# Ring slots freed by the store's semaphore, edge attributes in step order, one comparison for the one-hot blocks

## The diff under test

Three parts. (1) In the score stages the ring slot is freed by the semaphore of the spill store itself, one for each slot, instead of by SP after it has waited for the store. (2) In `s1`, SP copies the attributes from DRAM to DRAM into step order (`attr_slots`), one copy per step; in `s2` one DMA per set loads the four steps' attributes. (3) In every aggregate stage one VectorE comparison of 128x1024 writes the eight one-hot blocks of a set; before, VectorE copied 8 columns and wrote eight blocks one by one, or six for 8 heads, where GpSimd wrote the other two.

```diff
@@ gather_sets
-                            pool.wait_ge(f, i * (2 * NQ * per) + ((r * NQ + q + 1 - NQ) * per + CR))
+                            if per == 16:
+                                pool.wait_ge(f[q], i * 32 + (16 * r + 16))
+                            else:
+                                pool.wait_ge(f, i * (2 * NQ * per) + ((r * NQ + q + 1 - NQ) * per + CR))
@@ stage_scores, sync
-                                     G[:, q * 8 * width:(q + 1) * 8 * width]).then_inc(spilled, 16)
+                                     G[:, q * 8 * width:(q + 1) * 8 * width]).then_inc(spilled[q], 16)
                         if more >= 2:
                             sp.wait_ge(mt_done, s + (1 + CR))
                             load_dst(*after(i, q, 2))
-                        sp.wait_ge(spilled, s * 16 + 16)
-                        sp.sem_inc(spill_free, 1)
@@ stage_aggregate, sync, edge_w
                                 sp.wait_ge(z_done, s + (1 - NQ + CR))
-                                for u in range(4):
-                                    e = sp.value_load(estep[0:1, bass.ds(s * 4 + u, 1)], min_val=0, max_val=ST - 1)
-                                    sp.dma_start(GE[0:16, (q * 4 + u) * 256:(q * 4 + u + 1) * 256]
-                                                 .rearrange("f (g e) -> f g e", g=2),
-                                                 t["attr_t"][bass.ds(e * 2, 2), :, :].rearrange("g f e -> f g e")
-                                                 ).then_inc(attr_full[q], 16)
+                                sp.dma_start(GE[0:16, q * 1024:(q + 1) * 1024].rearrange("f (g e) -> f g e", g=8),
+                                             attr_slots[bass.ds(s, 1), :, :, :].rearrange("o g f e -> f (o g) e")
+                                             ).then_inc(attr_full[q], 16)
@@ stage_aggregate, gpsimd
                                 pool.wait_ge(sum_done, s * 4 + (4 - 8 + CR))
-                                if heads == 8:
-                                    pool.wait_ge(s_v, s + 1)
-                                    pool.sem_inc(s_dd, 1)
-                                    for k in range(MV, 8):
-                                        ins = nc.gpsimd.tensor_scalar(
-                                            M[q % 2][:, k * P:(k + 1) * P], iota_row[:],
-                                            dcol[:, 8 * q + k:8 * q + k + 1], None, ALU.is_equal)
-                                    ins.then_inc(mp_done, 1)
@@ stage_aggregate, tensor
-                        pe.wait_ge(attr_full[q], i * 64 + 64)
+                        pe.wait_ge(attr_full[q], i * 16 + 16)
...
-                        if heads == 8:
-                            pe.wait_ge(mp_done, s + 1)
@@ stage_aggregate, vector, prepare
                         dve.wait_ge(sum_done, s * 4 + (4 - 8 + CR))
-                        nc.vector.tensor_scalar(dcol[:, 8 * q:8 * q + 8], drel[:, bass.ds(s * 8, 8)], 1.0, None,
-                                                ALU.mult).then_inc(s_v, 1)
-                        dve.wait_ge(s_v, s + 1)
-                        for k in range(MV):
-                            c = 8 * q + k
-                            ins = nc.vector.tensor_scalar(M[q % 2][:, k * P:(k + 1) * P], iota_row[:],
-                                                          dcol[:, c:c + 1], None, ALU.is_equal)
-                        ins.then_inc(m_done, 1)
+                        nc.vector.tensor_tensor(v3(M[q % 2]), bc_mid(iota_row[:], 8), bc_in(drel[:, bass.ds(s * 8, 8)], P),
+                                                ALU.is_equal).then_inc(m_done, 1)
@@ stage_sum, sync
                         aside.loads(sp)
+                        aside.slots(sp)
                         aside.stores(sp)
@@ EdgeStatistics
+            def slots(self, sp):
+
+                with sp.Fori(0, SETS) as s:
+                    for u in range(4):
+                        e = sp.value_load(estep[0:1, bass.ds(s * 4 + u, 1)], min_val=0, max_val=ST - 1)
+                        sp.dma_start(attr_slots[bass.ds(s, 1), 2 * u:2 * u + 2, :, :],
+                                     t["attr_t"][bass.ds(e * 2, 2), :, :].unsqueeze(0)).then_inc(self.s_sl, 16)
+
             def stores(self, sp):
+                sp.wait_ge(self.s_sl, 16 * 4 * SETS)
                 sp.wait_ge(self.s_row, 1)
```

More of the change, by code:

```diff
@@ L100, in build @@
         edge_sum = dram("edge_sum", [P, NW])
+        attr_slots = dram("attr_slots", [SETS, 8, 16, P])
         carry_b = dram("carry_b", [P, 2])
@@ L433, in stage_scores @@
             db_full = [sem(f"{name}_db{q}") for q in range(2)]
-            mt_done, mm_done, read_done, spilled, spill_free = (sem(name + x) for x in
-                                                                ("_mt", "_mm", "_rd", "_sp", "_sf"))
+            spilled = [sem(f"{name}_sp{q}") for q in range(NQ)]
+            mt_done, mm_done, read_done = (sem(name + x) for x in ("_mt", "_mm", "_rd"))
             mul_done, act_red = sem(name + "_mul"), sem(name + "_ar")
@@ L442, in _ @@
                     gather_sets(pool, name, table, idx_src, G, width, idx_now, full,
-                                [(read_done, 1), (spill_free, 1)])
+                                [(read_done, 1), (spilled, 16)])
                 if heads == 4:
@@ L462, in _ @@
                 def _(sp):
-                    sp.sem_inc(spill_free, CR)
+                    for q in range(NQ):
+                        sp.sem_inc(spilled[q], 16)
                     def load_dst(i, q, s):
@@ L486, in _ @@
                         aside.stores(sp)
+                    for q in range(NQ):
+                        sp.wait_ge(spilled[q], 16 * (SETS // NQ) + 16)
                 @block.tensor
@@ L743, in stage_aggregate @@
                 o += NQ * 1024
-            dcol = A[:, o:o + 8 * NQ]
             idx_now = A[:, o + 64:o + 64 + 16 * NQ].bitcast(I32)
@@ L751, in stage_aggregate @@
                                                                   ("_m", "_y", "_s", "_a", "_z", "_r"))
-            s_v, s_dd, s_ones = sem(name + "_v"), sem(name + "_dd"), sem(name + "_one")
+            s_dd, s_ones = sem(name + "_dd"), sem(name + "_one")
             ya_done = sem(name + "_ya")
-            mp_done = sem(name + "_mp")
             lead = len(chunks)
-            MV = 6 if heads == 8 else 8
             def region(ss, c):
@@ L1597, in __init__ @@
                 (self.s_ld, self.s_m, self.s_cen, self.s_gm, self.s_g, self.s_r, self.s_rc, self.s_t, self.s_tw, self.s_v,
-                 self.s_var, self.s_std, self.s_row, self.s_row2) = (
+                 self.s_var, self.s_std, self.s_row, self.s_row2, self.s_sl) = (
                     sem("e_" + x) for x in ("ld", "m", "cen", "gm", "g", "r", "rc", "t", "tw", "v", "var", "std",
-                                            "row", "row2"))
+                                            "row", "row2", "sl"))
                 self.at = A[0:EP, 16384:16384 + EQ * 16]
```

## The program it belongs to

```python
# layer 0 (8 heads)
e = leaky_relu(a_src[src] + a_dst[dst], 0.2)          # scores
out = segment_sum(alpha[:, :, None] * xl[src], dst)   # attention sum
# layer 1, two relational convolutions
agg = segment_sum(H[src, etypes] * norm, dst)
# layer 2 (4 heads)
alpha = einsum('ehc,ehc->eh', q[dst], k[src]) / sqrt(128)
out = segment_sum(attn[:, :, None] * v[src], dst)
# layer 3
e = relu(_bn(edge_attr @ ee_w1 + ee_b1, ee_g1, ee_bb1)) @ ee_w2 + ee_b2
agg_edge = segment_sum(e, dst)
h = h + agg_edge
neigh = segment_sum(h[src], dst)
```

## Where the time went without the edit

| what | value |
|---|---|
| median of 3 executions | 8285.63 us (8280.59 to 8286.68) |
| the profiled execution, its own time | 8272.7 us |
| its span in the profile | 8271.0 us |
| busy in the span: PE, DVE, ACT, POOL | 51%, 40%, 21%, 57% |
| 1500 to 1600 us (inside `s0`): PE, DVE, POOL busy, clock | 57.62, 82.92, 93.55 us, 1.00 |
| 2200 to 3000 us (inside `s1`): PE, DVE, POOL busy, clock | 302.79, 153.10, 527.70 us, 0.57 |
| 4000 to 4500 us (inside `s2`): PE, DVE, ACT, POOL busy, clock | 313.93, 150.25, 133.82, 297.69 us, 0.70 |
| 6400 to 6500 us (inside `s3`): PE, DVE, POOL busy, clock | 100.00, 99.06, 59.54 us, 1.00 |

### One profiled run, no edit

The page is one execution under the profiler, slowest core; times in us unless marked ns, Lnnn a source line. Parts: engine busy times, 40 slices in busy tenths (PEclk is TensorE's granted clock), DMA queues, the critical chain, the costliest instruction groups (busy, mean ns, idle before and its releaser), DMA issues. The chain is left out here.

```text
span 8271.0 us, 90252 instructions
## 1 busy us (share of the span) xinstructions
PE 4247.2 (51%) x18952; PEld 3550.0 (43%) x18953; DVE 3279.1 (40%) x8629; ACT 1747.6 (21%) x7175; POOL 4741.1 (57%) x5021
## 2 busy tenths in 40 slices
PE   2232321554433335666666676666649997232224
PEld 2232321552323233454554555555538886222224
DVE  2121114783122123323232466566569998110003
ACT  0000000001000001222222355555446664000000
POOL 4666661893566663555565255555525552677773
PEclk6555555996655557666667778888879998565556
DMA  3444444543111112111111233333332221211111
GB/s 107 140 146 140 146 139 114 157 141 125 36 47 47 47 46 92 46 46 46 46 46 46 71 121 116 117 119 116 120 93 77 77 74 33 53 47 47 47 47 30
DMA packets 294163, 692.14 MB, mean 84 GB/s; under 512 B 86856, under 2 KB 139199, under 8 KB 292895
## 3 DMA queue, kind: packets, MB, share of 16 engines
q1 hardware_dynamic: 163356, 419.20, 15.7%
q0 software_dynamic: 130688, 271.45, 13.2%
HBM read 530.82 MB, written 159.49 MB: 83 GB/s over the span
## 5 line engine op out<-in xcount | busy, mean ns | idle before, releaser
L904 PE MATMUL PS<-arena 128*128 128x258 f32 (+2 forms) x6656 | 1492.7, 385 | 376.0 <-POOL arena L808 165.6
L904 PEld LDWEIGHTS PS<-arena 128*128 128x128 f32 x6656 | 1231.3, 205 | 609.9 <-DVE arena L955 162.8
L1058 PE MATMUL PS<-arena,att 128*128 x3328 | 705.2, 350 | 1429.4 <-issue 1133.7
L1058 PEld LDWEIGHTS PS<-arena,att 128*128 128x128 f32 x3328 | 613.2, 257 | 1522.0 <-issue 1520.4
L507 PE MATMUL PS<-arena 128*128 x3328 | 950.1, 451 | 463.5 <-DVE arena L568 405.2
L386 POOL DMA_INDIRECT arena<-tab_x,arena x832 | 788.6, 948 | 552.6 <-issue 367.0
L386 POOL DMA_INDIRECT arena<-tab_rel,arena x832 | 788.6, 948 | 535.8 <-ACT arena L860 286.9
L1007 POOL DMA_INDIRECT arena<-tab_rel,HT x782 | 751.9, 962 | 507.8 <-issue 229.5
L507 PEld LDWEIGHTS PS<-arena 128*128 128x128 f32 x3328 | 743.4, 228 | 669.9 <-issue 480.3
L1007 POOL DMA_INDIRECT arena<-tab_h,HT x782 | 784.6, 1003 | 394.8 <-issue 235.6
L386 POOL DMA_INDIRECT arena<-tab,arena x832 | 804.7, 967 | 313.5 <-issue 278.8
(11 more groups left out here) (263 smaller groups left out, 3963.5 us busy)
## 6 DMA issues: line engine op xcount, KB each, us to landing
arena<-drel_rows SPq DMA_DIRECT2D x208, 512.0 KB
spill<-arena SPq DMA_DIRECT2D x104, 544.0 KB
arena<-spill SPq DMA_DIRECT2D x104, 544.0 KB
spill<-arena SPq DMA_DIRECT2D x104, 516.0 KB
arena<-spill SPq DMA_DIRECT2D x104, 516.0 KB
tab_rel<-arena SPq DMA_DIRECT2D x50, 512.0 KB
arena<-tab,arena POOLq DMA_INDIRECT x832
arena<-tab_rel,arena POOLq DMA_INDIRECT x832
```

The lines of the kernel that those rows point to most:

```text
L904: ins = nc.tensor.matmul(PS[:, b:b + wc], M[q % 2][:, k * P:(k + 1) * P], rhs, start=(g == 0), stop=(g == 1))
L1058: ins = nc.tensor.matmul(acc, M[s % RM][:, k * P:(k + 1) * P], G[:, bass.ds(e * (2 * D) + g * D, D)], start=False, stop=True, skip_group_c ...
```

## On the chip

Change in run time: +2.4%.

The changed kernel takes 8483.31 us (median of 8, 8475.46 to 8498.17), the kernel before 8281.85 us (median of 8, 8274.71 to 8294.17) on the same chips: 1.0244 times as long, 95% interval 1.0233 to 1.0255. It is slower, by some 200 us. The profiled execution has a span of 8455.4 us, before 8271.0 us: 184.4 us more. That is less than the 201.5 us between the medians, as the profiled execution was the shortest of the changed kernel's; the table adds up to 184.4 us.

A forecast was written before the change was run, and what follows sets the result against it. It held that no one engine bounds the run and each stage has its own limit. Its terms summed as 8285 - 80 - 170 + 40 = 8075 us, between 7950 and 8240, with chance 0.88 for faster.

The forecast's parts named there:

- 40 us for the copies in the relational sum: In `s1`, 416 copies beside gathers of about 1100 us: 1290 us at 3.1 us each, much less without waits; 40 us longer likeliest.
- The strongest way to the other side: In `s1`, SyncE's copies stay above 3.5 us beside gathers, stage grows some 350 us, time near 8360 us; slower: chance 0.08.
- 170 us in the sum with edge features: In `s2`, one load per set removes most of POOL's wait for ScalarE, 212 us in 1000: 170 us saved over 1300.
- 80 us in the 8-head sum: In `s0`, comparisons leave POOL, VectorE sets the pace at 2.9 us: 0.75 us less for each of 104 sets, about 80 us.
- Nothing in the 4-head sum: In `s3`, PE is busy for 100 of 100 us at full clock, so cheaper one-hot blocks bring nothing.
- Nothing from the ring's slots: In the score stages, slots are rarely short of a store, which has three sets of 10 us to land: 0 us.

## Review

### Why the prediction was wrong

**The main cause.** The kernel is slower because 416 small copies, each of eight and a half SyncE instructions, were put beside gathers that slow SyncE down. From 2300 to 3000 us of the changed kernel SyncE gets through one instruction in 0.66 us, and once the gathers are over through one in 0.18 us. A copy takes 5.65 us in the one stretch and 1.55 us in the other; 191 copies are issued after 3100 us, and from 3123 to 3396 us all other engines wait for them. The relational sum `s1` grew from 1176.1 to 1486.3 us. With the attribute part alone undone it took 1178.8 us and the kernel 8180.1 us, 1.2% under the kernel before. Of the 307.5 us between 1178.8 and 1486.3, 272 us lie behind the last gather; the other 35 us are gathers that take longer beside the copies. With the same copies at fixed addresses, one instruction each, the kernel took 8180.83 us in one run.

**The step that failed: 40 us for the copies in the relational sum.** It took SyncE's 3.1 us per load from the next stage, held that it contained waits, and put the true pace at "much less". The opposite was so: 5.65 us per copy. In the trace of before there are no such waits: from 3500 to 4500 us, in which SyncE issues 310 loads, the profile lists none for it. What 3.1 us does contain is two paces. DMA issues of the kernel before from 4034 to 4052 us, where POOL issues gathers one after the other, and from 4002 to 4010 us, where it issues one:

```profile
arena<-in_attr_t SPq DMA_DIRECT2D x4, 16.0 KB
```

```profile
arena<-in_attr_t SPq DMA_DIRECT2D x6, 16.0 KB
```

Three stretches of 18 us full of gathers, from 4010, 4034 and 4059 us on, hold 13 loads: 4.2 us each, or 0.59 us for each of a load's seven instructions. In the 8 us with one gather a load takes 1.3 us. The step took the mean of the two, and it did not count instructions: a copy has 8.5, a load seven. 0.59 us times 8.5 gives 5.0 us, an estimate from the trace of before. The copies took 5.65 us, though POOL pauses now and then beside them too (69 gathers in 100 us, against 63 in the stage of the loads); this last difference stays open. Even 3.1 us gave 1290 us for a stage of 1176 us, so the doubt was in reach. The strongest way to the other side was named, a pace above 3.5 us and a stage longer by some 350 us, but at a chance of 0.08. It is what happened, with 310 us. That the time ended at 8483 us and not near 8360 us comes from the gains, which were smaller than forecast, and from a slip: the terms of that case add up to 8385 us.

**170 us in the sum with edge features: mis-sized, 46.5 us.** SyncE's loads did hold this stage: it waited for nothing, and with one load per set it waits 908 us in 1000. But the next limit lay close behind. The stage fell only from 1335.0 to 1288.5 us, from 12.8 to 12.4 us for a set, not towards the 10 us of eight gathers. Of the 46.5 us, 36.8 us belong to the loads, as the stage took 1325.3 us with the attribute part undone. POOL's waits for ScalarE fell over the whole stage from 286.9 to 187.6 us, by 99 us, and half of that was lost again in POOL itself, whose busy time rose from 783.4 to 832.2 us. POOL's gathers over the stage (count, shortest/median/longest ns), before and after:

```profile
L386 POOL DMA_INDIRECT arena<-tab_rel,arena x821: 938/944/1072, 3228.7 to 4543.1; - x165
```

```profile
L389 POOL DMA_INDIRECT arena<-tab_rel,arena x823: 949/955/1997, 3480.1 to 4744.5; - x165
```

The long ones stand beside the new comparison of VectorE, as at 4033 us in the next lines. From 3520 to 4400 us no gather without a comparison beside it takes more than 0.98 us, and those with one take 1.21 us in the mean. The prediction priced the wide comparison in the two attention sums and not in this stage. It is not the attribute part that does this: with that part undone POOL is busy for 825.4 us.

How POOL still comes to wait for ScalarE is seen in the timeline of the changed kernel: start, length, work [idle before], with POOL's gathers every 1.26 us up to 4023.77 us.

```profile
4010.63 1.09 ACT L850 ACTIVATE arena<-PS 128x512 f32<-128x512 f32 x2 [7.78 <-DMA arena<-prob_rows]
...
4015.09 0.51 DVE L937 TENSOR_TENSOR arena<-arena,PS 128x128 f32 x2 [12.60 <-issue]
...
4023.77 0.95 POOL L389 DMA_INDIRECT arena<-tab_rel,arena  x1 [0.30 <-issue]
4028.40 1.05 DVE L937 TENSOR_TENSOR arena<-arena,PS 128x128 f32 x4 [5.11 <-DMA spill<-arena]
4028.45 2.45 ACT L845 ACTIVATE arena<-arena,wgt 128x128 f32<-128x128 f32 x8 [16.73 <-DMA spill<-arena]
...
4032.63 0.96 POOL L389 DMA_INDIRECT arena<-tab_rel,arena  x1 [7.91 <-ACT arena L850]
...
4033.46 1.23 DVE L915 TENSOR_TENSOR arena<-iota_row,drel 128x1024 f32<-128x1024 f32 x1
4033.89 1.62 POOL L389 DMA_INDIRECT arena<-tab_rel,arena  x1 [0.30 <-issue]
```

While POOL issues gathers, VectorE idles 12.60 us for no recorded reason and ScalarE does nothing for 16.73 us; the ring of four slots runs out, POOL stops, and 4.6 us after its last gather began both go on at full speed. (The DMAs that the lines name as releasers, of `spill` and `prob_rows`, belong to other stages and are not to be trusted.) That ScalarE and VectorE are held by the same thing as SyncE is read from the trace; no run isolated it in this stage.

**80 us in the 8-head sum: right in kind, 59.2 us.** The sum priced the wide comparison at 1.23 us, as it runs in a stage where POOL does no arithmetic. In this sum, where POOL's product and copy run beside it, it takes 1.53 us, and POOL's copy takes 0.71 us instead of 0.23 us. VectorE sets the pace, as forecast, but a set passes in 3.06 us, not 2.9. The Trainium skill, "SBUF — State Buffer", section "Who interferes with whom", says that a VectorE instruction with two inputs in SBUF contends with a GpSimd instruction that reads SBUF. The trace agrees: both comparison and copy grew.

**Nothing in the 4-head sum: right.** The stage took 743.8 us before and 742.5 us after. PE is busy for 100.00 of 100 us in both. VectorE's share fell from 99.06 to 76.44 us, although its comparison took 2.50 us here and slowed POOL's product beside it from 1.91 to 2.40 us; that brought nothing, as VectorE was not the limit there.

**Nothing from the ring's slots: about right, not isolated.** The 8-head scores went from 1204.3 to 1210.2 us, the 4-head scores from 1415.9 to 1397.2 us. No run changed this part alone. With the attribute part undone, which leaves the score stages as in the changed kernel, they took 1200.8 and 1399.7 us. So the same code differs by 9 us in the 8-head scores, and nothing can be read from them; the 4-head scores are 16 to 19 us shorter in both traces than in the one of before, and whether that is the ring's doing stays open.

### What to carry to other kernels

Before work is put "beside" a stage of indirect DMAs, count the instructions that the issuing engine runs for it, register arithmetic and assertions included, and price each at what it costs in that stage's own trace; here that was 0.66 us each between 2300 and 3000 us. A mean over a stage hides such a price where the stage pauses: read it in a stretch without pauses. A small dynamic loop is worth cutting in instructions: with four numbers read at once and no assertions the kernel went from 2.4% slower to 1.0% faster than before. But then ask what is left of the gain: without any copies it was 1.2% faster, so no run shows a gain from the copies as such, not even the one with one instruction each. And a stage ends with its slowest helper: a stretch in which every engine's busy time is 0.00 is the first thing to look for when a faster part makes a kernel slower.

### What the runs showed of the hardware that was not expected

While GpSimd issues indirect DMAs one after the other, the sequencers of other engines (the profile's SPq and ACTq) go on in steps. SyncE's register instructions of 29 to 69 ns last up to 0.7 or 1.4 us, 0.66 us per instruction on average from 2300 to 3000 us; with the copies issued by ScalarE in its place it is 0.57 us. It ends with the gathers: in the changed kernel the last one begins at 3093.68 us, and from 3100 us on every register instruction of the copies has its fixed length again, while TensorE and VectorE work on until 3123 and 3120 us. So it is not their work that slows SyncE. The pace is not the same everywhere: from 2000 to 2100 us it was 11 us per copy, from 2100 to 2300 us, with 53 gathers in 100 us instead of 69, 3.0 us. What made the first of these stretches so slow stays open. TensorE shows the steps too in the kernel before, at the end of `s1` (timeline: start, length, work, idle before):

```profile
3112.72 0.37 PE L1058 MATMUL PS<-arena,att 128*128 x1 [2.42 <-issue]
...
3118.32 11.86 PE L1058 MATMUL PS<-arena,att 128*128 x88 [0.81 <-issue]
```

From 3100 us on one matmul record comes in 1.0 to 2.8 us while gathers are issued, then 88 in 11.86 us. That the gathers and this pace go together is shown; by what path they hold the other sequencers is not.

Gathers in turn are held by VectorE: one that runs beside a comparison of 128x1024 with both inputs in SBUF, the on-chip memory, took up to 2.00 us, all others at most 0.98 us (from 3520 to 4400 us). When each copy moved 1 KB instead of 16 KB, it took 6.09 instead of 5.65 us beside the gathers, and without them both the DMA instruction and the reading of the step number took longer (673 against 539 ns, 617 against 268 ns); that is left open.
